# A two-layer graph convolution on one core: a third bank and buffer in the edge loop, shorter gathered blocks, and a reordered start

## The chip, the cores and the metric

The kernel runs on one core of a Trainium2 chip. The metric is the device time of one execution in microseconds (us); lower is better. Engines are named PE (TensorE, matrix products), DVE (VectorE), ACT (ScalarE), POOL (GpSimd, which here issues the indirect DMAs) and SP (which issues the plain DMAs).

## The reference

Two graph convolutions over 18,750 nodes and 300,000 random edges, then one output row per request (512 x 200 requests):

```python
def gcn_conv(x, W, b, src, dst, n):
    h = x @ W
    deg = jnp.zeros((n,), h.dtype).at[dst].add(1.0) + 1.0
    dinv = jax.lax.rsqrt(deg)
    norm = dinv[src] * dinv[dst]
    agg = jax.ops.segment_sum(h[src] * norm[:, None], dst, num_segments=n)
    return agg + h * (dinv * dinv)[:, None] + b
src, dst = (edge_index[0], edge_index[1])
h = gcn_conv(emb, W1, b1, src, dst, NTOKEN)
nodes = gcn_conv(h, W2, b2, src, dst, NTOKEN)
return nodes[input.reshape(-1)].reshape(b_, l_, NINP)
```

The node rows are 64 numbers wide. No nonlinearity stands between the layers, so both weight matrices are multiplied into one at the start.

## The kernel before

Nodes lie in 147 blocks of 128. Node rows are kept as three bfloat16 parts (192 columns) whose sum is the float32 value.

*Start.* SP loads both sides of the edges, the weights, requests and embeddings. DVE makes constants, waits for the weights (L1315), copies the weight product out of PSUM (L1317 to L1324), and then takes the targets apart (L1328 to L1333). A histogram of the targets, one-hots by DVE times one-hots on PE, gives the degrees. DVE then builds a sort key for each edge (L1353 to L1363), cell numbers (L1366 to L1383) and signs.

*Sort.* DVE sorts all edges by key with exchanges; PE transposes between the passes. Meanwhile PE and ACT multiply the embeddings by the weights. ACT ranks the cells in the sorted line.

*The layers.* Each layer runs over the same edges, in 490 batches (NB) of four tiles (BT) of 128 edges. The first 120 target blocks are covered by cells: 40 superblocks (SPE) of three blocks, each against 49 windows of three source blocks. For each tile of 128 edges PE first *gathers* (L1134): three matmuls with source one-hots pick the source rows out of the table in SBUF into a PSUM bank. ACT copies that bank into a buffer (`grow`, L980). PE then *scatters* (L1199): three matmuls with target one-hots add the rows into the sums of the superblock. A half batch is two tiles, one PSUM bank and one copy by ACT. There are two such banks (`pg`, psum 0 and 1), two `grow` buffers and two buffers of target one-hots (`dwin`). DVE makes the target one-hots, four instructions a batch (L1774), and the source one-hots, three instructions for two batches (`s_build`, L1679), in two slots.

The order is written out by hand and is the same for both layers. In batch j PE waits for DVE's target one-hots (`d_ready`), works the planned tiles of the batch (`z_tiles`), and then for each half h waits for ACT's copy (`evac`), gathers half h of batch j+1 and scatters half h of batch j. DVE, at the top of batch j, waits until batch j-2 is scattered (`ymm`, L1767), takes finished sums out, and makes one-hots; `s_build` comes last.

*Gathered blocks.* The last 27 blocks (ZB) and edges that overflow their cell come another way. POOL gathers 128 rows of the table in DRAM by an indirect DMA (L829) into a ring of 18 tiles; DVE makes one one-hot per tile (L1758), and PE adds the tile up in bank 6 (L1165). Each block takes 18 tiles (ZT), the last one 10 (ZLAST), padded with a row of zeros. A function of due times (`planned`, L469) gives each batch its tiles; there are 598 a layer, 478 of them for blocks.

*Guests.* Bank 7 (`pt`) serves in layer 0 to turn cell rows (L1104), for two lists (L1219, L1223), and for late sums of 12 superblocks (L1182).

*Output.* In layer 1 SP stores finished node rows, and POOL gathers them for the requests (L780, L785) and scatters them to the output (L794), placed between the tiles by `moves` (L545).

A check that a block or cell overflowed (`flag`) leads to a repair path (`If(many >= 1)`), which rebuilds everything edge by edge.

Of the kernel before, what the change touches and what calls it, by code (L numbers as in the profile page):

```python
# [62 lines left out]
ZT, ZLAST = 18, 10  # L63
# [13 lines left out]
UR = 4  # L77

# [43 lines left out]
def gcn_program(nc, r_input, emb, w1, b1, w2, b2, edges, out):  # L122
# [9 lines left out]
    with ctx:  # L132
# [51 lines left out]
        oh = sb("oh", [P, 2, (P + BLOCKS) * HH], BF16)  # L184
        steps_oh = sb("steps_oh", [P, 2, P * HH], BF16)

        ONE_HALF = (P + BLOCKS) * HH
        halves = [oh[:, 0, :], oh[:, 1, :], raw[:, 4 * EC:4 * EC + ONE_HALF // 2].bitcast(BF16)]
        grow = steps_oh[:, :, 0:BT * ROW]
        dwin = oh[:, :, :].rearrange("p h e -> p (h e)")[:, 0:2 * BT * SUP * P].rearrange("p (s t e) -> p s t e", s=2, t=BT)  # L190
# [79 lines left out]
        pg = psum[0:2]  # L270
        py = [psum[2:4], psum[4:6]]
        pz, pt = psum[6], psum[7]

        emb_in = sem("emb_in")
        edge_in = sem("edge_in")
# [72 lines left out]
        setup_mm = sem("setup_mm")  # L348
        node_tr = sem("node_tr")
# [119 lines left out]
        def planned(layer):  # L469
# [13 lines left out]
            for j in range(NB):  # L483
# [94 lines left out]
        def prep_steps(j):  # L578
            return [(name, g) for g in range(1, GT) for name, after in (("begin", 0), ("rel", 4), ("dst", 6))
                    if prep_at(g) + after == j]  # L580

        assert prep_at(EARLY) - 3 > RANKED + 1
        PREPARED = prep_at(GT - 1) + 6
        LIST_AT = PREPARED + 3
        assert LIST_AT + LIST_STEP * 17 + 8 < LISTED - 8, (LIST_AT, LISTED)

# [16 lines left out]
        def _(sp):  # L603
            for n, side in ((1, dst_raw), (0, src_raw)):
                sp.dma_start(side[:, 0:EFULL], edges[n][0:EFULL * P].rearrange("(p j) -> p j", p=P)).then_inc(edge_in, 16)
# [3 lines left out]
            sp.dma_start(b2r[:, :], b2.rearrange("(a f) -> a f", a=1).to_broadcast([P, F])).then_inc(w_in, 16)  # L609
            sp.dma_start(req[:, :], r_input.rearrange("a b -> (a b)").rearrange("(p t) -> p t", p=P)).then_inc(req_in, 16)  # L610
            sp.wait_ge(const, 1)
            for n, side in ((1, dst_raw), (0, src_raw)):
                sp.dma_start(side[0:EREST, EFULL:EFULL + 1],
                             edges[n][EFULL * P:EDGES].rearrange("(p a) -> p a", a=1)).then_inc(edge_in, 16)
# [286 lines left out]
        def _(act):  # L901
            act.wait_ge(nlo_ready, 1)
# [71 lines left out]
            for layer in range(2):  # L974
                for j in range(NB + LAG):
                    if j < NB:
                        act.wait_ge(ymm, layer * NB + j - 1 + FREE)
                        for h in range(2):
                            act.wait_ge(gmm, 2 * layer * NB + 2 * j + h + 1)
                            act.activation(grow[:, j % 2, h * 2 * ROW:(h + 1) * 2 * ROW], pg[h][:, 0:2 * ROW],  # L980
# [19 lines left out]
        def _(pe):  # L1000
# [8 lines left out]
            pe.wait_ge(const, 3)  # L1009
# [18 lines left out]

            pe.wait_ge(hist_oh, 1)
# [70 lines left out]
            def turn_cells(g):  # L1100
                pe.wait_ge(cell_in[g % 2], 16 * (g // 2 + 1))
                if g:
                    pe.wait_ge(lanes_ready, g)
                pe.transpose(pt[:, 0:P], cell_row[:, g % 2, 0:P], ident[:, :]).then_inc(cell_tr, 1)  # L1104
# [3 lines left out]
            for n in range(ZT):  # L1108
                h = n // (ZT // 2)
                mm = pe.transpose(psum[5 + h][:, (n - h * (ZT // 2)) * ZB:(n + 1 - h * (ZT // 2)) * ZB],  # L1110
                                  z_rows[0:ZB, n * P:(n + 1) * P], ident[0:ZB, 0:ZB])
                if n % (ZT // 2) == ZT // 2 - 1:
# [3 lines left out]
            for layer in range(2):  # L1116
# [13 lines left out]
                def gather(j, t, k):  # L1130
# [3 lines left out]
                    mm = pe.matmul(pg[t // 2][:, t % 2 * ROW:(t % 2 + 1) * ROW], s_oh[:, j // 2 % 2, k, e:e + P],  # L1134
# [18 lines left out]
                def z_tiles(j):  # L1153
# [21 lines left out]
                    if mini:  # L1175
                        pe.wait_ge(flag_ready, 1)
                        if MINI[layer][j] != LATE[0]:
                            pe.wait_ge(mini_out, LATE.index(MINI[layer][j]))
# [742 lines left out]
```

## Time and profile before

| | |
|---|---|
| median of 3 runs | 3841.2 us (3839.72 to 3849.22) |
| profiled execution | 3840.76 us |
| its span, first to last instruction | 3838.6 us |
| busy PE, DVE, ACT, POOL | 2847.1, 3039.5, 1378.2, 1610.0 us |
| mean granted TensorE clock | 0.876 of full |

The span is what the trace shows; the profiled execution's own time is 2.2 us longer. Layer 0 begins at about 1049 us and ends at about 2322; layer 1 follows and its last matmul is at 3769. Matmuls are pipelined and their ends are modelled, so a busy PE is not PE at its peak; spans on POOL are rough. A wait is put down to the releaser that the profile infers from semaphore events; "issue" is time in which the engine waited for nothing that the profile shows, and "remote", or "another core or an unknown queue", stands for a releaser that is not in the trace.

### The profile page before, as it was taken

What the parts mean: (1) busy time and instruction counts of PE and PEld (TensorE: products, weight loads), DVE (VectorE), ACT (ScalarE), POOL (GpSimd) and SP (SyncE); (2) the same over time, 40 slices, a digit from 0 to 9 for tenths busy, and PEclk for the clock granted to TensorE, in tenths of its full rate; (3) what the DMA queues carried; (4) which work ended last, traced back from release to release, by engine and by line L of the source; (5) the groups of instructions that cost most, each with busy time, mean ns of one, the idle gap of its engine ahead of it and who ended that gap; (6) DMA issues with size and microseconds to landing.
All of it is one profiled execution on the core that took longest, in us unless ns stands there. A gap on an engine that the chain in (4) does not pass through costs nothing.

```text
span 3838.6 us, 76903 instructions
## 1 busy us (share of the span) xinstructions
PE 2847.1 (74%) x28710; PEld 2567.7 (67%) x28710; DVE 3039.5 (79%) x8825; ACT 1378.2 (36%) x3222; POOL 1610.0 (42%) x1465
## 2 busy tenths in 40 slices
PE   7996534431267888999999996789888888888950
PEld 6885223221167778888889886788887777777850
DVE  8999999999768998888888885677676766666840
ACT  6774212210343333444444442333333333333420
POOL 2000000000155544655555553566565566656445
PEclk9998666655589999999999998899899999999975
DMA  3000000001123322333333334345444333223311
GB/s 80 0 0 0 25 13 13 17 12 3 33 68 82 81 76 77 92 86 87 88 89 93 84 85 131 101 122 139 120 133 125 86 76 78 76 71 78 82 44 19
DMA packets 222545, 265.53 MB, mean 69 GB/s; under 512 B 117035, under 2 KB 129595, under 8 KB 221931
## 3 DMA queue, kind: packets, MB, share of 16 engines
q1 hardware_dynamic: 175654, 192.44, 17.4%
q0 software_dynamic: 46560, 68.64, 9.3%
q8 instruction: 211, 3.46, 0.4%
q14 instruction: 120, 0.98, 0.1%
HBM read 209.13 MB, written 52.07 MB: 68 GB/s over the span
## 4 chain that ended last, share of the span: by engine, by line
PE 50%; DVE 35%; another core or an unknown queue 6%; issue 4%; ACT 2%; POOL 1%; DMA 1%; SPq 1%; DVEq 0%; POOLq 0%; ACTq 0%
PE ps L1134 19%; PE ps L1199 18%; PE ps L1019 8%; DVE oh L1774 8%; DVE keys L1449 6%; DVE keys L1450 6%; DVE keys L1679 4%; DVE zoh L1758 2%; PE ps L1165 2%; PE ps L1170 1%; PE ps L1085 1%; ACT steps_oh L980 1%; DVE arena L1685 1%; DVE keys L1464 1%
## 5 line engine op out<-in xcount | busy, mean ns | idle before, releaser
L829 POOL DMA_INDIRECT zring<-table,sidx x1196 | 1333.1, 1115 | 1039.4 <-PE ps L1165 587.8
L980 ACT ACTIVATE steps_oh<-ps 128x384 bf16<-128x384 f32 x1960 | 947.7, 490 | 1729.0 <-PE ps L1134 1270.0
L1134 PE MATMUL ps<-arena,keys 128*128 128x192 bf16 x11760 | 1340.3, 252 | 269.3 <-issue 139.6
L1199 PE MATMUL ps<-steps_oh,oh 128*128 128x192 bf16 x11760 | 1337.9, 251 | 30.5 <-ACT steps_oh L980 19.7
L1134 PEld LDWEIGHTS ps<-arena,keys 128*128 128x128 bf16 x11760 | 1016.0, 100 | 331.9 <-issue 191.0
L1774 DVE TENSOR_SCALAR oh<-io_h,dl 128x384 bf16<-128x384 int16 x3920 | 1011.4, 320 | 85.4 <-remote 52.3
L1199 PEld LDWEIGHTS ps<-steps_oh,oh 128*128 128x128 bf16 x11760 | 1034.0, 100 | 41.2 <-ACT steps_oh L980 20.1
L1679 DVE TENSOR_SCALAR keys<-keys,lanes 128x1024 bf16<-128x1024 int16 x1470 | 627.4, 481 | 17.4 <-DMA keys<-srel 12.9
L1758 DVE TENSOR_SCALAR zoh<-io_h,dl 128x128 bf16<-128x128 int16 x956 | 224.7, 262 | 299.1 <-PE ps L1199 157.4
L749 POOL DMA_INDIRECT arena<-line,row_i x17 | 18.0, 1059 | 1002.0 <-DVEq L1520 997.5
L1085 PE MATMUL ps<-ident,keys 128*128 128x128 f32 x464 | 101.5, 412 | 317.1 <-DVE keys L1450 312.6
L1085 PEld LDWEIGHTS ps<-ident,keys 128*128 128x128 f32 x464 | 93.2, 222 | 333.7 <-DVE keys L1450 328.8
L1165 PE MATMUL ps<-zring,zoh 128*128 128x192 bf16 x956 | 195.7, 253 | 101.5 <-DVE oh L1774 75.6
L908 ACT ACTIVATE steps_oh<-colf,arena 128x128 bf16<-128x128 f32 x784 | 240.3, 389 | 79.0 <-PE ps L1019 78.9
L1449 DVE TENSOR_TENSOR keys<-keys 128x1280 f32<-128x1280 f32 (+4 forms) x212 | 247.6, 1168 | 17.0 <-ACT keys L951 9.2
L1283 DVE TENSOR_TENSOR oh<-iorep,arena 128x1024 bf16<-128x1024 bf16 (+1 forms) x392 | 259.5, 723 | 0.4 <-DVE arena L1333 0.4
L1450 DVE TENSOR_TENSOR keys<-keys 128x1280 f32<-128x1280 f32 (+4 forms) x212 | 246.3, 1162 | 0.0
L1019 PE MATMUL ps<-oh 128*128 128x147 bf16 x1568 | 231.2, 314 | 0.3 <-DVE oh L1283 0.3
L1019 PEld LDWEIGHTS ps<-oh 128*128 128x128 bf16 x1568 | 173.2, 118 | 40.8 <-DVE oh L1283 17.7
L1165 PEld LDWEIGHTS ps<-zring,zoh 128*128 128x128 bf16 x956 | 86.4, 99 | 150.7 <-DVE oh L1774 111.8
L1761 DVE TENSOR_SCALAR ooh<-io_h,dl 128x384 bf16<-128x384 int16 x240 | 76.8, 328 | 133.2 <-remote 83.3
L951 ACT ACTIVATE keys<-ps 128x512 f32<-128x512 f32 x70 | 41.4, 597 | 315.2 <-PE ps L1085 315.2
(263 smaller groups left out, 1697.2 us busy)
## 6 DMA issues: line engine op xcount, KB each, us to landing
keys<-srel SPq DMA_DIRECT2D x490, 256.0 KB
out<-res SPq DMA_DIRECT2D x50, 512.0 KB
zring<-table,sidx POOLq DMA_INDIRECT x1196
table<-arena SPq DMA_DIRECT2D x19, 384.0 KB, 2.8
table<-sgn_l SPq DMA_DIRECT2D x40, 144.0 KB
nodes<-arena SPq DMA_DIRECT2D x40, 96.0 KB
arena<-in_L_rec_edge_index SPq DMA_DIRECT2D x2, 1171.5 KB, 6.6
arena<-nodes,oidx POOLq DMA_INDIRECT x108
```

Source lines behind the costliest of these rows:

```text
L829: pool.indirect_dma_start(out=zring[:, i % RING, :], out_offset=None, in_=rows_of, in_offset=bass.IndirectOffsetOnAxis(ap=sidx[:, col:col ...
L980: act.activation(grow[:, j % 2, h * 2 * ROW:(h + 1) * 2 * ROW], pg[h][:, 0:2 * ROW], ACT.Copy).then_inc(evac, 1)
L1019: mm = pe.matmul(bank[:, 0:BLOCKS], lane[:, t // TT, :, t % TT] if steps is None else stp[:, t, :], blk[:, t // TT, :, t % TT], start=Fals ...
L1134: mm = pe.matmul(pg[t // 2][:, t % 2 * ROW:(t % 2 + 1) * ROW], s_oh[:, j // 2 % 2, k, e:e + P], xtab[:, (w * WIN + k) * ROW:(w * WIN + k + ...
L1165: pe.matmul(pz[:, 0:ROW], zoh[:, u, :], zring[:, u, :], start=False, stop=(n == (ZT if blk < ZB - 1 else ZLAST) - 1)).then_inc(zmm, 1)
L1199: mm = pe.matmul(sums(sl, k), dwin[:, j % 2, t, k * P:(k + 1) * P], grow[:, j % 2, t * ROW:(t + 1) * ROW], start=False, stop=(w == CELLS - ...
L1283: dve.tensor_tensor(o.rearrange("p (s j t) -> p s j t", s=HH // TT, t=TT), iorep[:, 0:m, :].unsqueeze(1).to_broadcast([P, HH // TT, m, TT] ...
L1449: dve.tensor_tensor(b[:, :, 0, :], a[:, :, 0, :], a[:, :, 1, :], ALU.min).then_inc(k_stage, 1)
L1450: dve.tensor_tensor(b[:, :, 1, :], a[:, :, 0, :], a[:, :, 1, :], ALU.max).then_inc(k_stage, 1)
L1679: made = dve.tensor_scalar(s_oh[:, p % 2, k, :], srow[:, p % 2, :], lanes[:, k:k + 1], None, ALU.is_equal)
L1758: dve.tensor_scalar(zoh[:, place[item], :], io_h[:, 0:P], dl[:, col:col + 1], None, ALU.is_equal)
L1774: made = dve.tensor_scalar(dwin[:, j % 2, t, :], io_h[:, off:off + SUP * P], dl[:, c:c + 1], None, ALU.is_equal)
```

## The change

Four things change together.

- *Three banks and three buffers in the layers.* Halves take banks 0, 1 and 7 in turn, as `bank_plan` lays out ahead of time; the guests of bank 7 become guests of whichever of the three was used longest ago, and hold it for four batches. PE gathers three halves ahead (AHEAD). `grow` and `dwin` have three buffers (DEEP). DVE at the top of batch j waits until batch j-3 is scattered and takes out the sums of batch j-3. `s_build` gets a wait of its own for the gathers that used the slot. The target step of a cell row comes one batch later, and the wait before the next gathered block is one batch longer.
- *17 and 9 tiles* for the gathered blocks in place of 18 and 10.
- *Targets first.* SP loads the targets, then the weights, then the rest of the targets, and only then the sources, requests and embeddings. There are separate semaphores for the two sides.
- *Weights by ACT.* The weight product is copied out of PSUM by ACT, and DVE makes its cell numbers before it waits for the targets.

The diff, cut to its core:

```diff
-ZT, ZLAST = 18, 10
+ZT, ZLAST = 17, 9
+ZH = -(-ZT // 2)
...
+DEEP = 3
+AHEAD = 3
...
-        grow = steps_oh[:, :, 0:BT * ROW]
-        dwin = oh[:, :, :].rearrange("p h e -> p (h e)")[:, 0:2 * BT * SUP * P].rearrange("p (s t e) -> p s t e", s=2, t=BT)
+        grow = grow_t[:, 0:DEEP * BT * ROW].rearrange("p (s e) -> p s e", s=DEEP)
+        dwin = oh[:, 0:DEEP * BT * SUP * P].rearrange("p (s t e) -> p s t e", s=DEEP, t=BT)
...
-                        wait_until = j + 3
+                        wait_until = j + 2 + DEEP - 1
...
+        def bank_plan(layer):
+            last = {bank: (0, 0, ("half", -1)) for bank in (0, 1, 7)}
...
+            def take(j, who, until):
+                nonlocal count
+                bank = min((b for b in last if last[b][1] <= j), key=lambda b: last[b][0])
+                before = last[bank][2]
+                count += 1
+                last[bank] = (count, until, who)
+                return bank, before
+            for x in range(AHEAD):
+                half_at.append(take(0, ("half", x), 0))
+            for j in range(NB):
+                for guest in guests_at(layer, j):
+                    guest_at[guest] = take(j, guest, j + 4)
+                for x in (2 * j + AHEAD, 2 * j + AHEAD + 1):
+                    if x < 2 * NB:
+                        half_at.append(take(j, ("half", x), 0))
+            return half_at, guest_at
...
         @block.sync
+            edges_in(1, dst_raw, dst_in)
             sp.dma_start(w1s[:, :], w1).then_inc(w_in, 16)
...
+            sp.wait_ge(const, 1)
+            rest_in(1, dst_raw, dst_in)
+            edges_in(0, src_raw, src_in)
+            rest_in(0, src_raw, src_in)
             sp.dma_start(req[:, :], ...)
...
         @block.scalar
+            act.wait_ge(setup_mm, 1)
+            act.wait_ge(w_in, 64)
+            act.activation(w1t[:, 0:F], psum[6][:, 0:F], ACT.Copy).then_inc(w_turned, 1)
...
+            act.activation(c12[:, :], psum[4][:, 0:F], ACT.Copy).then_inc(w_made, 1)
...
-                        act.wait_ge(ymm, layer * NB + j - 1 + FREE)
+                        act.wait_ge(ymm, layer * NB + j + 1 - DEEP + FREE)
...
         @block.tensor
-            pe.wait_ge(const, 3)
+            pe.wait_ge(w_turned, 3)
...
+            pe.wait_ge(w_made, 3)
             pe.wait_ge(hist_oh, 1)
...
+                def gather_half(x):
+                    bank_free(*HALF_BANK[layer][x][1])
+                    if x and x % 4 == 0:
+                        pe.wait_ge(s_ready, layer * NPAIR + FREE + x // 4 + 1)
+                    for t in (x % 2 * 2, x % 2 * 2 + 1):
+                        for k in range(WIN):
+                            gather(x // 2, t, k)
+                for x in range(AHEAD):
+                    gather_half(x)
...
                         pe.wait_ge(evac, 2 * layer * NB + 2 * j + h + 1 + FREE)
-                        if j + 1 < NB:
-                            for t in (2 * h, 2 * h + 1):
-                                for k in range(WIN):
-                                    gather(j + 1, t, k)
+                        if 2 * j + h + AHEAD < 2 * NB:
+                            gather_half(2 * j + h + AHEAD)
...
         @block.vector
-            dve.wait_ge(setup_mm, 1)
-            dve.wait_ge(w_in, 64)
-            dve.tensor_copy(w1t[:, 0:F], psum[6][:, 0:F])
...
-            dve.wait_ge(edge_in, 64)
...
+            dve.wait_ge(dst_in, 32)
...
+            dve.wait_ge(src_in, 32)
             key_a, key_b = key_t
...
                 def s_build(p):
                     dve.wait_ge(srow_in[p % 2], ...)
+                    if p >= 2:
+                        dve.wait_ge(gmm, 2 * layer * NB + 4 * p - 4)
...
-                    dve.wait_ge(ymm, layer * NB + j - 1 + FREE)
-                    taken_out(j - 2, j - 1)
+                    dve.wait_ge(ymm, layer * NB + j + 1 - DEEP + FREE)
+                    taken_out(j - DEEP, j + 1 - DEEP)
```

## Rows read from the trace of the kernel before

**Rows 1.** Stretches: busy us (and instructions) of each engine, clock, DMA share, GB/s

```profile
1049.00:1536.00 487.00, 391.15 (x4260) 361.57 (x4261) 401.45 (x1487) 182.27 (x377) 261.27 (x248) 0.94 0.30 77
1536.00:2322.00 786.00, 725.46 (x8493) 691.39 (x8491) 679.05 (x2539) 336.35 (x740) 444.58 (x379) 1.00 0.35 87
2400.00:3552.00 1152.00, 976.32 (x10624) 908.77 (x10624) 808.06 (x2981) 394.22 (x819) 704.74 (x644) 0.94 0.38 101
3645.00:3775.00 130.00, 60.81 (x633) 55.98 (x631) 43.29 (x154) 24.40 (x50) 64.56 (x65) 0.70 0.15 39
```

**Rows 2.** Chain of waits by line: 1536 to 2322, then 2400 to 3552

```profile
by line: PE ps L1199 28.5%; PE ps L1134 27.2%; DVE oh L1774 13.6%; DVE keys L1679 7.7%; issue 3.2%; DVE zoh L1758 2.8%; another core or an unknown queue 2.8%; PE ps L1165 2.6%; PE ps L1170 2.4%; DVE arena L1685 1.7%; DVE arena L1725 1.6%; D
...
by line: PE ps L1134 30.5%; PE ps L1199 27.9%; another core or an unknown queue 11.1%; DVE oh L1774 8.4%; issue 4.6%; DVE keys L1679 4.0%; PE ps L1165 3.1%; ACT steps_oh L980 2.2%; DVE zoh L1758 2.2%; PE ps L1170 2.1%; DVE arena L1685 1.3%;
```

**Rows 3.** Waits of PE, 1536 to 2322: us in total, times, longest

```profile
PE ps L1165 <- DVE oh L1774: 16.9, 34, 1.7
PE ps L1134 <- issue: 14.5, 17, 1.8
PE ps L1134 <- ACT steps_oh L980: 11.0, 11, 2.7
```

**Rows 4.** Waits of PE, 2400 to 3552

```profile
PE ps L1134 <- issue: 70.4, 65, 5.9
PE ps L1134 <- ACT steps_oh L980: 49.0, 49, 3.6
PE ps L1165 <- DVE oh L1774: 20.2, 30, 3.2
...
PE ps L1170 <- DVE oh L1774: 8.6, 14, 1.2
```

**Rows 5.** Waits of DVE, 1049 to 1536

```profile
DVE zoh L1758 <- remote: 34.4, 12, 14.4
DVE zoh L1758 <- PE ps L1199: 23.7, 22, 4.7
```

**Rows 6.** Timeline, 2836.3 to 2841.2: start us, us, engine, line [idle before <-releaser]

```profile
2836.49 0.66 PE L1134 MATMUL ps<-arena,keys 128*128 128x192 bf16 x6
2836.84 0.26 DVE L1758 TENSOR_SCALAR zoh<-io_h,dl 128x128 bf16<-128x128 int16 x1 [1.09 <-PE ps L1199]
...
2837.48 0.66 PE L1134 MATMUL ps<-arena,keys 128*128 128x192 bf16 x6
...
2840.53 0.49 ACT L980 ACTIVATE steps_oh<-ps 128x384 bf16<-128x384 f32 x1 [1.67 <-PE ps L1134]
...
2841.08 0.34 PE L1134 MATMUL ps<-arena,keys 128*128 128x192 bf16 x2 [0.99 <-issue]
```

**Rows 7.** Timeline, the start and the cell numbers

```profile
4.51 0.92 SPq L613 DMA_DIRECT2D arena<-in_L_rec_edge_index  x2
...
7.37 0.15 DVE L1312 TENSOR_TENSOR diff<-ident 128x1 f32<-128x1 f32 x1
...
13.02 0.34 PE L1008 MATMUL ps<-ident,w1s 64*128 64x64 f32 x1 [13.02 <-DMA b2r<-in_L_rec_b]
...
15.94 1.38 DVE L1328 TENSOR_SCALAR keys<-arena 128x2352 int32<-128x2352 int32 x1
...
362.02 0.18 DVE L1367 TENSOR_SCALAR group<-cell 128x17 int32<-128x17 int32 x1
...
364.51 0.15 DVE L1383 CAST odd<-odd_i 128x1 f32<-128x1 int32 x1
```

**Rows 8.** DMA issues by line: count, KB each, median us to landing

```profile
arena<-in_L_rec_edge_index SPq DMA_DIRECT2D x2, 1171.5 KB, 6.6
...
arena<-in_L_rec_edge_index SPq DMA_DIRECT2D x2, 0.4 KB, 9.4
```

**Rows 9.** Groups of POOL's instructions: 1536 to 2322, then 2400 to 3552

```profile
L829 POOL DMA_INDIRECT zring<-table,sidx x379 | 445.1, 1175 | 312.9 <-PE ps L1165 195.0 <-issue 54.3 <-PE ps L1170 30.6
...
L829 POOL DMA_INDIRECT zring<-table,sidx x532 | 586.2, 1102 | 411.7 <-PE ps L1165 218.4 <-issue 93.4 <-remote 53.3
```

More of the change, by code:

```diff
@@ L1101, in turn_cells, with bank_free @@
                 pe.wait_ge(cell_in[g % 2], 16 * (g // 2 + 1))
+                bank, before = GUEST_BANK[0][("turn", g)]
                 if g:
-                    pe.wait_ge(lanes_ready, g)
-                pe.transpose(pt[:, 0:P], cell_row[:, g % 2, 0:P], ident[:, :]).then_inc(cell_tr, 1)
+                    bank_free(*before)
+                pe.transpose(psum[bank][:, 0:P], cell_row[:, g % 2, 0:P], ident[:, :]).then_inc(cell_tr, 1)
+            def bank_free(what, n):
+                if what == "half" and n >= 0:
+                    pe.wait_ge(evac, 2 * layer * NB + n + 1 + FREE)
+                if what == "turn":
+                    pe.wait_ge(lanes_ready, n + 1)
+                if what == "mini":
+                    pe.wait_ge(mini_out, n + 1)
+                if what == "over":
+                    pe.wait_ge(o_sources, 1)
+                if what == "flag":
+                    pe.wait_ge(flag_ready, 1)
             turn_cells(0)
@@ L1176, in z_tiles @@
                         pe.wait_ge(flag_ready, 1)
-                        if MINI[layer][j] != LATE[0]:
-                            pe.wait_ge(mini_out, LATE.index(MINI[layer][j]))
+                        bank, before = GUEST_BANK[layer][("mini", LATE.index(MINI[layer][j]))]
+                        bank_free(*before)
+                        pt = psum[bank]
                         ring = [rows_in(item) for item in mini]
@@ L1204, in _ @@
                 pe.wait_ge(s_ready, layer * NPAIR + FREE + 1)
-                for t in range(BT):
-                    for k in range(WIN):
-                        gather(0, t, k)
+                def gather_half(x):
[7 more added lines that the diff above has]
+                    gather_half(x)
                 for j in range(NB):
@@ L1218, in _ @@
                             pe.wait_ge(lanes_ready, GT)
-                            pe.transpose(pt[:, 0:OT], o_list[0:OT, :], ident[0:OT, 0:OT]).then_inc(o_tr, 1)
+                            bank, before = GUEST_BANK[0][("over", 0)]
+                            bank_free(*before)
+                            pe.transpose(psum[bank][:, 0:OT], o_list[0:OT, :], ident[0:OT, 0:OT]).then_inc(o_tr, 1)
                         if j == LIST_AT + LIST_STEP * 17 + 6:
@@ L1222, in _ @@
                             pe.wait_ge(o_sources, 1)
-                            pe.matmul(pt[:, 0:1], ones[:, :], bad_h[:, :], start=True, stop=True).then_inc(bad_mm, 1)
+                            bank, before = GUEST_BANK[0][("flag", 0)]
+                            bank_free(*before)
+                            pe.matmul(psum[bank][:, 0:1], ones[:, :], bad_h[:, :], start=True, stop=True).then_inc(bad_mm, 1)
                     z_tiles(j)
```

123 lines of the change are left out of this document (73 added, 50 removed).

## The prediction, made before the changed kernel ran

> **What bounds the kernel now.** I read the table of stretches first, then the chain of waits by stretch, the lists of waits of PE and DVE, the timeline, and the groups by line of POOL. Nothing is one-sided in the two layers, which take some 2,700 of the 3838.6 us of span. Early in layer 0 DVE is the busiest engine (401 of 487 us); late in layer 0 PE is (725 of 786) with DVE close behind (679); in layer 1 PE has 976 of 1152, DVE 808, and the granted clock is 0.94 instead of 1.00 [rows 1]. So no engine is full and all wait for each other. The chain says the same: late in layer 0 it runs 56% in the two matmul lines and 21% in the two largest DVE lines, and in layer 1 there are 11% more in an untraced releaser [rows 2].
>
> How they wait is in the lists. PE's waits are of two kinds. Before a gather (L1134) it waits for ScalarE's copy out of a PSUM bank. Those waits are named ACT or "issue"; the latter too I take for the copy, because in the timeline the matmul put down to "issue" begins 0.06 us after a copy ends (2840.53 + 0.49, then 2841.08) [rows 6]. Before a gathered tile (L1165, L1170) it waits for DVE's one-hots. Late in layer 0 the first kind is 14.5 + 11.0 us in 28 waits, the second 16.9 us in 34 [rows 3]; in layer 1 they are 70.4 + 49.0 us in 114 and 20.2 + 8.6 us in 44 [rows 4]. Early in layer 0 it is DVE that waits for PE's sums, 34.4 + 23.7 us in 34 waits [rows 5].
>
> Why copies are late: a half batch is 6 gather and 6 scatter matmuls, 0.99 us from one gather to the next (2836.49, 2837.48). The copy of the second begins at 2840.53, about 2.5 us after that gather's part of it, half, has ended; a copy takes 0.49 [rows 6]. With two banks PE can run two halves ahead, and when a copy comes 2.5 us late both are used up. The Trainium skill says (Perfetto Trace Analysis, "Tensor Engine Instruction (MATMUL, LD_WEIGHTS)") that the profiler estimates a matmul's end and that the semaphore goes out only once PSUM has acknowledged. The trace agrees so far as ACT's start here lies behind the recorded end; no row shows the acknowledgement.
>
> **The change, part by part.**
>
> Start. DVE ends its constants at 7.52 and then waits for weights: PE's transpose is released at 13.02 by the landing of b2r, and DVE gets to the targets at 15.94 [rows 7]. Now ScalarE makes the copies and DVE does the cell numbers first (2.64 us of tiny links, at 362.02 to 364.66 before), so it is ready at 10.2. It must still wait for the targets: their rest is issued past const as before, but with one 1171 KB load ahead of it and not two. Landing takes 9.4 us for the rest and 6.6 for a whole side [rows 8]. The rests were issued at 4.51 [rows 7]; with two issues fewer ahead I take 4.4, which gives 11.0 (with 6.6) to 13.8 (with 9.4). I take 11, nearer to the load that is still ahead of it, so DVE starts about 5 us sooner, and the 2.64 us are gone from their old place, where all waits for DVE: **-8 us** (bounds -4.5 and -8.4). ScalarE's six copies and PE's wait for them cost nothing: they run before PE's first histogram matmul, whose one-hots stand behind five passes of DVE over the targets, 1.38 us each [rows 7]. Without that cover they would cost what the old wait did, up to 5 us. Sources, requests and embeddings now stand behind SP's wait for const, which is over by 4.51 at the latest, and are wanted only behind the histogram, hundreds of microseconds later.
>
> Tiles. 27 blocks with 17 tiles (the last with 9) make 54 gathered tiles fewer, 27 a layer. Each costs POOL 1.10 to 1.18 us [rows 9] and 0.30 between issues, DVE 0.26 for a one-hot and PE one matmul, a sixth of 0.49 [rows 6]. On the path lies at most DVE's 0.26, so 54 x 0.26 = 14; at the least 0. **-6 us**. It relieves POOL by 27 x 1.4 = 38 us in layer 1.
>
> Three banks. A gather now goes out three halves ahead, so a copy has one more half, 0.99 us, before PE misses it. The wait of the gather for its bank is the wait for half x-3, for which the scatter of the same step waits anyway: nothing. In layer 0 the guests (15 turned cell tiles, 12 late sums, two lists) hold a bank for four batches each, some 116 of 490 batches with the old slack. Three buffers for ScalarE's rows and DVE's windows give DVE one more batch, 2 us, before it waits for PE or PE for it. Moving the target step a batch later and the wait between blocks a batch longer costs nothing: both lie behind that lead.
>
> What that gives I work out from the waits, taking their lengths as exponentially spread (an assumption): of waits of mean m, a slack s leaves m exp(-s/m).
> - Early layer 0: of 58.1 us in DVE, one wait is 14.4 and one 4.7, longer than the lead; of the 39 left I take **-35**.
> - Late layer 0: 25.5 us in 28 waits, mean 0.91, leaves 0.31 each: -17. The DVE kind, mean 0.5 against 2 us: all, -17. Another 18 us of PE's idle time stand in no large row; a third: -6. **-40** together.
> - Layer 1: 119.4 us in 114 waits, mean 1.05, leaves 0.41: -73. DVE kind 28.8 us, mean 0.65: -27. With fewer gaps the granted clock rises; from 0.94 to 0.97 is 3% of 976, -29. I give 29 back to POOL, which then stands nearer to its own rate. **-100** (bounds: 0, and all idle time, 1152 - 976 = 176, with 29 for the clock).
>
> Bounds for layer 0: 0, and 61 (all PE idle late) + 67 (all DVE idle early but for those two waits). POOL is not the cap: 704.7 busy in 644 instructions with 0.30 between is 898 of 1152 in layer 1 [rows 1]. A gather takes 1175 ns where DVE is 86% busy and 1102 where it is 70% [rows 9]; with 23 tiles fewer in this stretch (32 us) and 0.073 us more for each of 509, POOL needs 898 - 32 + 37 = 903. The Trainium skill says (SBUF — State Buffer, "Who interferes with whom") that a VectorE instruction in a two-port mode locks GpSimd out for its whole length; by that rule this change slows its own gathers as DVE idles less. The two gather times agree with it. The tail does not move: from 3645 on POOL has 65 instructions in 130 us, with PE down to 61, and the span ends 64 us later [rows 1].
>
> Sum: 8 + 6 + 35 + 40 + 100 = 189 us, from 3838.6 to 3649.6 of span; 2.2 us lie around it (3840.8 in all, against a median of 3841.2): **3652 us**.
>
> **The rivals.**
> - *Layer 1 gives nothing.* As PE quickens, POOL issues back to back, and where it does so now (3645 to 3775) PE has 61 of 130 us [rows 1]. If the releases come later as POOL comes denser, they eat the third bank. For it: the 11% of the chain [rows 2]. Against: POOL has a fifth of the stretch left. 3841 - 89 = 3752.
> - *All slack is recovered.* 8 + 6 + 67 + 61 + 176 + 29 = 347: 3494. Against it: waits of 2.5 us and more outlast one half.
> - *Depth does nothing*, because the waits come from engines that are behind on average and not by turns. Only start and tiles stay: 3827. Against: no engine is at 95%.
> - *Slower.* With gathers three halves ahead PE wants DVE's source one-hots half a batch sooner, and they are the last thing DVE does in a batch; there are still two slots of them, and DVE now waits there for PE to leave the old one. If DVE is not ahead, each of 490 pairs of batches costs up to 0.99 us of a PE that is held in order. At a quarter of that, with none of the depth's gain, 14 off and 121 on: 3948. It makes the kernel slower by 0.3% from 0.05 us a pair. Against: DVE's other buffers now let it come a batch sooner, twice that half.
>
> **How the numbers follow.** A measurement of this kernel can tell about 0.3% (11.5 us) from no change. My forecast, with its own range 3590 to 3715, has a chance of 0.56; layer 1 without gain (3715 to 3790) 0.20; all recovered (3490 to 3590) 0.12; depth without effect 0.06, half of it within 0.3%; slower 0.06. Leaving out the lower half of the third and the last two, the range is 3550 to 3785. Faster 0.91, same 0.03, slower 0.06.
>
> **What would show it.** The first target instruction of DVE near 11 us and the sort about 8 us earlier; 1142 gathered tiles, not 1196; PE's waits before gathers in layer 1 down from 119 to about 45 us; PE busy over 90% there; POOL's gathers nearer to 1175 ns; the tail of some 194 us from the last large store unchanged. Wrong if the clock stays at 0.94, if PE's waits move to the source one-hots, or if a block overflows: 17 tiles hold 2176 edges, and one with that many sends the kernel through its repair path at many times the cost. In the reference's drawn edges the fullest of these blocks has 2154 and the last 1040 of 1152, so I give that no chance of its own.

## The result, and the profile after

Over eight executions each, the changed kernel took 3785.5 us (3775.0 to 3799.4) and the kernel before 3845.0 (3838.3 to 3856.1): 0.985 of the time before, 95% interval 0.983 to 0.987. The direction held, the size did not: some 59 us of the 189 forecast, half a microsecond above the range. The profiled execution took 3772.8 us, with a span of 3771.0 against 3838.6.

Stretches of the changed kernel, cut at the same places of the program as [rows 1] (the last one from where the burst of output gathers begins), with the same columns:

```profile
1040.00:1527.00 487.00, 399.72 (x4306) 371.72 (x4307) 404.10 (x1497) 184.40 (x384) 258.19 (x240) 0.93 0.30 77
1527.00:2287.00 760.00, 724.76 (x8428) 703.35 (x8425) 665.56 (x2504) 331.15 (x732) 473.15 (x360) 0.97 0.36 88
2365.00:3510.00 1145.00, 1013.27 (x10899) 937.84 (x10898) 823.12 (x3036) 397.02 (x839) 709.36 (x635) 0.93 0.38 102
3573.00:3771.00 198.00, 69.82 (x642) 56.73 (x639) 42.49 (x150) 24.19 (x50) 101.49 (x104) 0.64 0.15 31
```

PE is busier in all three, as meant, but the granted clock did not rise: 0.93, 0.97 and 0.93 against 0.94, 1.00 and 0.94. In layer 1 PE issues 10,899 matmuls in 1145 us, 9.52 per us, against 9.22 before; it is busy 88% of the stretch, not over 90.

The gather line's instructions, layer 0 and layer 1 of the changed kernel, then of the kernel before (count, duration in ns, first and last start):

```profile
L1212 PE MATMUL ps<-arena,keys x5880: 242/246/368, 1040.5 to 2284.6; 128*128 128x192 bf16 x196
L1212 PE MATMUL ps<-arena,keys x5880: 242/246/368, 2305.7 to 3699.4; 128*128 128x192 bf16 x196
```

```profile
L1134 PE MATMUL ps<-arena,keys x5880: 242/246/368, 1049.3 to 2321.1; 128*128 128x192 bf16 x196
L1134 PE MATMUL ps<-arena,keys x5880: 242/246/368, 2340.3 to 3736.3; 128*128 128x192 bf16 x196
```

The burst of output gathers begins at 3573.26, before at 3644.94. So the 67.6 us of span come from the start (8.8), layer 0 (1271.8 to 1244.1, 27.7) and layer 1 up to that burst (1304.6 to 1267.6, 37.0); the step between the layers takes 1.9 more and the tail 4.1 more (193.7 to 197.7).

Waits of PE in the changed kernel, 1527 to 2287, then 2365 to 3510 (us in total, times, longest), to be held against [rows 3, 4]:

```profile
PE ps L1212 <- issue: 18.8, 28, 3.1
PE ps L1278 <- issue: 8.0, 19, 0.9
...
PE ps L1212 <- ACT grow_t L1041: 2.0, 5, 0.8
...
PE ps L1240 <- DVE oh L1860: 0.3, 1, 0.3
```

```profile
PE ps L1212 <- issue: 66.5, 148, 1.2
PE ps L1278 <- issue: 46.7, 89, 1.1
PE ps L1212 <- ACT grow_t L1041: 5.0, 11, 1.0
```

The waits for VectorE's one-hots are gone, and those that name ScalarE are down from 49.0 to 5.0 us. But "issue" stays, in twice as many and shorter pieces, and it now stands before the scatter line L1278 as well, which had no such row before. The timeline shows what these pieces are. Start of the burst of output gathers, changed kernel:

```profile
3596.39 0.94 POOL L832 DMA_INDIRECT arena<-nodes,oidx  x1 [0.30 <-issue]
3596.68 0.32 PE L1212 MATMUL ps<-arena,keys 128*128 128x192 bf16 x1 [1.11 <-issue]
3597.64 0.94 POOL L832 DMA_INDIRECT arena<-nodes,oidx  x1 [0.30 <-issue]
3598.09 0.10 PEld L1212 LDWEIGHTS ps<-arena,keys 128*128 128x128 bf16 x1 [2.73 <-issue]
3598.80 0.32 PE L1212 MATMUL ps<-arena,keys 128*128 128x192 bf16 x1 [1.79 <-issue]
3598.89 0.94 POOL L832 DMA_INDIRECT arena<-nodes,oidx  x1 [0.30 <-issue]
3599.50 0.10 PEld L1212 LDWEIGHTS ps<-arena,keys 128*128 128x128 bf16 x1 [1.30 <-issue]
3600.14 0.94 POOL L832 DMA_INDIRECT arena<-nodes,oidx  x1 [0.30 <-issue]
3600.19 0.32 PE L1212 MATMUL ps<-arena,keys 128*128 128x192 bf16 x1 [1.07 <-issue]
```

A group of six gather matmuls waits for nobody between its first and its last (but for the table, in the first 25 halves of layer 1), and takes 0.49 us. Here its matmuls come singly, 1.4 and 2.1 us apart, while GpSimd issues a gather every 1.25 us. PE's own stream is held up, and no buffer can help that. The clock pays as well: after a stand from 1689 to 1692 the groups of six take 0.96 us in place of 0.49, at a granted clock of 0.50 (1692.3 to 1700), the lower of its two levels; from 1660 to 1689 it was 1.00. The other face of it is the late release, here late in layer 0:

```profile
1683.87 0.94 POOL L881 DMA_INDIRECT zring<-table,sidx  x1 [0.30 <-issue]
...
1685.11 0.95 POOL L881 DMA_INDIRECT zring<-table,sidx  x1 [0.30 <-issue]
...
1686.01 0.66 PE L1212 MATMUL ps<-arena,keys 128*128 128x192 bf16 x6
...
1686.36 0.94 POOL L881 DMA_INDIRECT zring<-table,sidx  x1 [0.30 <-issue]
...
1691.67 0.49 ACT L1041 ACTIVATE grow_t<-ps 128x384 bf16<-128x384 f32 x1 [3.78 <-remote]
1691.74 1.28 DVE L1764 TENSOR_SCALAR keys<-keys,lanes 128x1024 bf16<-128x1024 int16 x3 [1.08 <-remote]
1692.27 0.78 PEld L1212 LDWEIGHTS ps<-arena,keys 128*128 128x128 bf16 x6 [3.28 <-issue]
```

The matmuls recorded from 1686.01 to 1686.67 are the half that ScalarE copies at 1691.67: 5 us late, in a run of seven gathers at 1.25 us. VectorE is let go in the same moment, and PE's weight loads, its lead used up, stand for 3.28 us.

I counted both faces in every trace. A copy is late if it starts over 1 us after the last matmul of its half ended. A stand is a gap of over 0.45 us between the starts of two matmuls: at the head of a group of six (a wait can do that) or inside one (nothing in the program can, with the exception above); its length is counted less the 0.08 us that one matmul takes. Of all late copies, 56 of 349 in the kernel before and 142 of 481 in the changed one begin with ScalarE busy right up to their start, so some are late behind other work of ScalarE. In the kernel before, copies are late in two of the 156 + 348 + 307 halves of its three stretches that end while GpSimd is at the first indirect gather or scatter of a run (issues with under 0.45 us between them), in 0.42 to 0.58 of those that end at the third or fourth, and in 0.75 to 0.85 at the fifth to seventh.

| kernel | of the time before | layer 0, us | layer 1, us | late copies, layer 0 / 1 | stands at heads, layer 1, us | stands inside, layer 1, us |
|---|---|---|---|---|---|---|
| before | 1 | 1271 | 1395 | 122 / 227 | 242 | 0 |
| changed | 0.985 | 1243 | 1393 | 151 / 330 | 88 | 183 |
| two slots, two ahead | 0.994 | 1281 | 1401 | 103 / 209 | 244 | 0 |
| three slots, two ahead | 0.992 | 1258 | 1426 | 134 / 244 | 315 | 2 |
| no row gathers | 0.878 | 1125 | 1149 | 8 / 46 | 48 | 54 |
| the same, two slots | 0.897 | 1172 | 1181 | 4 / 37 | 98 | 2 |
| 18 and 10 tiles | 0.997 | 1270 | 1438 | 180 / 354 | 95 | 218 |
| fill 128 x 1 | 0.991 | 1251 | 1453 | 219 / 330 | 102 | 207 |
| fill 128 x 128 | 0.974 | 1219 | 1384 | 161 / 331 | 105 | 151 |
| fill 128 x 256 | 0.966 | 1262 | 1355 | 32 / 130 | 77 | 85 |
| the same, two slots | 0.984 | 1289 | 1343 | 8 / 94 | 157 | 1 |
| two chained fills | 1.008 | 1271 | 1452 | 6 / 50 | 47 | 61 |
| fill by layer | 0.959 | 1239 | 1349 | 186 / 176 | 78 | 92 |

Layer times run from the end of the first half's gathers to that of the last, in one execution each and on several chips (the kernel before ran in 3845 to 3884 us on them), so the ratio is the measure and a layer's time can be off by a few per cent: the changed kernel's second profile, on the last chip, has 1267 and 1441 us at a ratio of 0.987. The end of layer 1 lies in the burst of output gathers: from the first half to half 931 of 980 it took 1305.4 us before and 1268.2 changed, and the last 48 halves 89.8 and 124.7, so that the column shows no gain.

What a stand at a head waits for can be told as well. In layer 1 of the kernel before, 121 of the 133 stands before gathers (176 of 194 us) end within 0.15 us of the end of the copy that they wait for, and every one of these copies is late. In the changed kernel 44 such stands are left, 29 us. So the third half did cover late copies; the stands inside groups are new.

### The profile page after: what moved, and what is told of

Its sections match the earlier page's. It is cut to its first block, busy times and chain, and to the rows that moved or that the text cites. A ratio compares the mean times of both kernels' runs of the same rounds, so it can differ in the third digit from the quotient of the medians.

```text
span 3771.0 us, 78925 instructions
## 1 busy us (share of the span) xinstructions
PE 2877.4 (76%) x28655; PEld 2595.9 (69%) x28655; DVE 3019.6 (80%) x8765; ACT 1368.6 (36%) x3228; POOL 1622.3 (43%) x1411
## 4 chain that ended last, share of the span: by engine, by line
PE 64%; DVE 23%; issue 7%; ACT 1%; another core or an unknown queue 1%; POOL 1%; SPq 1%; DMA 1%; DVEq 0%; POOLq 0%; ACTq 0%
PE ps L1212 26%; PE ps L1278 25%; PE ps L1081 8%; DVE keys L1528 6%; DVE keys L1529 6%; DVE oh L1860 2%; PE ps L1243 2%; DVE keys L1764 2%; PE ps L1248 1%; PE ps L1148 1%; DVE keys L1543 1%; DVE keys L1544 1%; POOL out L846 1%; DVE keys L1568 1%
## 5 line engine op out<-in xcount | busy, mean ns | idle before, releaser
L881 POOL DMA_INDIRECT zring<-table,sidx x1142 | 1350.4, 1183 | 964.0 <-PE ps L1243 500.2
L1212 PE MATMUL ps<-arena,keys 128*128 128x192 bf16 x11760 | 1375.5, 253 | 237.0 <-issue 142.2
L1041 ACT ACTIVATE grow_t<-ps 128x384 bf16<-128x384 f32 x1960 | 937.6, 490 | 1679.2 <-PE ps L1212 1151.9
L1278 PE MATMUL ps<-grow_t,oh 128*128 128x192 bf16 x11760 | 1377.8, 253 | 101.6 <-issue 99.0
L1212 PEld LDWEIGHTS ps<-arena,keys 128*128 128x128 bf16 x11760 | 1026.3, 100 | 317.3 <-issue 245.0
L1278 PEld LDWEIGHTS ps<-grow_t,oh 128*128 128x128 bf16 x11760 | 1037.8, 101 | 150.6 <-issue 138.9
L1764 DVE TENSOR_SCALAR keys<-keys,lanes 128x1024 bf16<-128x1024 int16 x1470 | 630.1, 483 | 92.8 <-DMA keys<-srel 33.3
L1844 DVE TENSOR_SCALAR zoh<-io_h,dl 128x128 bf16<-128x128 int16 x902 | 209.5, 261 | 260.8 <-remote 127.1
L969 ACT ACTIVATE grow_t<-colf,arena 128x128 bf16<-128x128 f32 x784 | 240.4, 389 | 78.8 <-PE ps L1081 78.8
L1243 PE MATMUL ps<-zring,zoh 128*128 128x192 bf16 x902 | 183.5, 253 | 9.9 <-issue 8.0
L832 POOL DMA_INDIRECT arena<-nodes,oidx x88 | 88.1, 1001 | 92.5 <-DMA nodes<-arena 66.3
```

Source lines behind the costliest of these rows:

```text
L881: pool.indirect_dma_start(out=zring[:, i % RING, :], out_offset=None, in_=rows_of, in_offset=bass.IndirectOffsetOnAxis(ap=sidx[:, col:col ...
L969: last_step = act.activation(steps_oh[:, s, t * P:(t + 1) * P], colf[:, :], ACT.Sign, bias=nlo[:, bass.ds(i * (HU * HH) + ((3 * s + 2) * H ...
L1041: act.activation(grow[:, (layer * NB + j) % DEEP, h * 2 * ROW:(h + 1) * 2 * ROW], psum[HALF_BANK[layer][2 * j + h][0]][:, 0:2 * ROW], ACT. ...
L1212: mm = pe.matmul(bank[:, t % 2 * ROW:(t % 2 + 1) * ROW], s_oh[:, j // 2 % 2, k, e:e + P], xtab[:, (w * WIN + k) * ROW:(w * WIN + k + 1) * ...
L1243: pe.matmul(pz[:, 0:ROW], zoh[:, u, :], zring[:, u, :], start=False, stop=(n == (ZT if blk < ZB - 1 else ZLAST) - 1)).then_inc(zmm, 1)
L1278: mm = pe.matmul(sums(sl, k), dwin[:, (layer * NB + j) % DEEP, t, k * P:(k + 1) * P], grow[:, (layer * NB + j) % DEEP, t * ROW:(t + 1) * ROW],
```

## The experiments

The expectations weigh two theories. Theory A: when GpSimd issues gathers back to back, TensorE's results are released late to the other engines. Rival C: the lateness is TensorE's own, of its instruction stream or its clock, whatever GpSimd does.

**What the depth is worth.** Two slots and two halves ahead, the rest of the change kept:

```
-DEEP = 3
-AHEAD = 3
+DEEP = 2
+AHEAD = 2
```

> The changed kernel with two slots and two halves ahead, as before; the targets' earlier load and the 17 and 9 tiles stay. Both theories take the start at -6 to -8 us and the tiles at 0 to -10, so 3822 to 3838 us: the depth itself is then worth about 40 to 50 us. If the depth did nothing and the tiles made the gain, this runs as the changed kernel does, near 3786.

Measured 0.994 (0.992 to 0.996). Start and tiles give 0.6% (23 us), the third slot on top of them 0.9% (35 us).

**Rows left out.** GpSimd gathers the first 18 tiles of rows in layer 0 and no more, none in layer 1; the sums are made of what lies in the ring.

```
+                    if layer or i >= RING:
+                        continue
                     pool.indirect_dma_start(
                         out=zring[:, i % RING, :], out_offset=None, in_=rows_of,
...
-                    pe.wait_ge(gathered[i % RING], 16 * (i // RING + 1 + ring_used(layer, i % RING)))
+                    pe.wait_ge(gathered[i % RING], 16)
```

> All row gathers by GpSimd in the two layers after the first 18 are left out; TensorE multiplies the same number of tiles, with the rows that lie there, so the sums are not the reference's. Theory A, that TensorE's releases reach the other engines late when GpSimd issues gathers back to back: the lateness goes, TensorE runs near the 1184 matmuls per 100 us of its best stretch, the layers lose 185 and about 220 us, and the time is 3300 to 3450 us. Rival C, that the lateness is TensorE's own (its instruction stream, its clock): 3650 to 3786.

Measured 0.878 (0.877 to 0.880), 3406 us. Its stretch and PE's waits in layer 1, 2250 to 3200:

```profile
2250.00:3200.00 950.00, 945.07 (x11390) 939.35 (x11388) 836.43 (x3181) 429.48 (x879) 153.25 (x112) 1.00 0.32 99
```

```profile
PE ps L1214 <- issue: 2.9, 7, 0.9
PE ps L1214 <- DVE keys L1766: 1.4, 1, 1.4
```

With the same matmuls, PE is full, the clock is 1.00, its upper level, throughout, and the waits are gone. PE's instruction stream is the same, so the hold does not come from it; rival C falls. The leaving out also takes away the waits for landings and the traffic, so it shows the size of what gathers cost here, not that all of it is the hold. One more rival, that the gathers' traffic holds up the loading of TensorE's instructions, the kept trace speaks against: of the changed kernel's 276 stands inside groups 42 have a packet of the larger instruction queue (q8) under way in them or in the 1 us before, 15%, against 23% of stretches of the same lengths taken at random.

The same with two slots and two halves ahead (both edits):

> Two slots and two halves ahead, and the row gathers after the first 18 left out, as in the kernel without rows. If GpSimd's crowding ate the depth's gain (theory A), the third slot is worth more here than the 1% it was worth with gathers: 0.895 to 0.925 of the time before, against 0.878 with depth. If the depth is worth little by itself, 0.878 to 0.888.

Measured 0.897 (0.895 to 0.898), 3485 us. Without gathers the third slot is worth 1.8% of the time before, twice what it is worth with them.

**Fills between gathers.** After each row gather GpSimd fills a scratch tile, and the next gather waits for it:

```
+        space = sb("space", [P, 256], BF16)
...
                         in_offset=bass.IndirectOffsetOnAxis(ap=sidx[:, col:col + 1], axis=0)).then_inc(gathered[i % RING], 16)
+                    pool.memset(space[:, :], 0.0).then_inc(spent, 1)
+                    pool.wait_ge(spent, layer * NI + i + 1)
```

> After each row gather GpSimd fills a scratch tile of 128 x 256 bf16, and the next gather waits for it, so gathers follow at 1.6 to 1.8 us in place of 1.25 at the closest. Theory A: fewer runs of three and more, fewer late releases, 3660 to 3750 us. Rival C: nothing is gained, and GpSimd, some 60% busy in layer 1, falls behind: 3786 to 3900.

Measured 0.966 (0.964 to 0.969). GpSimd in layer 1:

```profile
2601.43 0.33 POOL L886 MEMSET space<- 128x256 bf16 x1
2602.03 0.95 POOL L883 DMA_INDIRECT zring<-table,sidx  x1 [0.27 <-POOL space L886]
2602.99 0.33 POOL L886 MEMSET space<- 128x256 bf16 x1
2603.59 0.95 POOL L883 DMA_INDIRECT zring<-table,sidx  x1 [0.27 <-issue]
```

Gathers go at 1.55 us at the closest; from 2610 to 2650 they follow 1.55 to 1.72 us apart without a break, and no copy there is over 0.4 us late. Of the 94 stands inside groups that are left, 87 begin with two or more output gathers or scatters, which have no fill between them, in the 8 us before. More work on GpSimd made the kernel faster. It has a price, in VectorE's groups of the whole run, this kernel and then the changed one:

```profile
L1864 DVE TENSOR_SCALAR oh<-io_h,dl 128x384 bf16<-128x384 int16 x3920 | 1189.4, 364 | 74.4 <-remote 59.2 <-PE ps L1282 15.2
```

```profile
L1860 DVE TENSOR_SCALAR oh<-io_h,dl 128x384 bf16<-128x384 int16 x3920 | 1005.5, 318 | 89.9 <-PE ps L1278 81.6 <-remote 6.0 <-issue 1.5
```

The one-hots went from 318 to 364 ns. The Trainium skill (SBUF — State Buffer, "Who interferes with whom") has VectorE in a two-port mode and GpSimd shut each other out of a shared pair of ports; this agrees. The same section says that TensorE never waits on anyone. That is about the memory's ports; TensorE's stands inside its groups, while GpSimd issues gathers, are not shown to come from them.

With the tile of 128 x 1, and of 128 x 128:

> As the spaced kernel, with a scratch tile of 128 x 1 in place of 128 x 256, so that GpSimd holds no memory port for long (VectorE was 290 us busier with the long fills, and set 56% of the chain). Theory A, back-to-back gathers make TensorE's releases late and a small gap ends that: 0.93 to 0.96 of the time before, at or under the spaced kernel's 0.966. Rival: it was the pace and not the gap, and gathers every 1.4 us are as bad as every 1.25: 0.97 to 0.99.

> A fill of 128 x 128 between row gathers in place of 128 x 256: gathers at about 1.4 to 1.45 us, VectorE slowed half as much. Between the short fill (1.33 us, 0.991) and the long (1.55 us, 0.966): 0.962 to 0.985 if the pace decides.

Measured 0.991 (0.989 to 0.992) and 0.974 (0.972 to 0.976). Gathers went at 1.33 and 1.44 us at the closest. So a gap alone is not it, and the rival of the first of these two holds: 1.33 us is no better than 1.25, and each step to 1.44 and 1.55 gains. The long fill with two slots and two halves ahead:

> The spaced kernel (a fill of 128 x 256 between row gathers) with two slots and two halves ahead. Theory A: the third slot regains what crowding took, 1.5 to 2% against the 0.9% it was worth without the fills, so 0.980 to 0.988 of the time before, against 0.966 with three. Rival: the fill helps any depth alike, and the third slot is worth 0.9% or less: 0.966 to 0.976.

Measured 0.984 (0.982 to 0.986): with gathers held to 1.55 us the third slot is worth 1.8%, as without gathers.

**Two and three chained fills of 128 x 1**, each waiting for the one before; at row gathers, then also after the output gathers and scatters issued among them, then three, then two with two slots:

```
+            def pause():
+                for _ in range(2):
+                    pool.memset(space[:, :], 0.0).then_inc(spent, 1)
+                    fills[0] += 1
+                    pool.wait_ge(spent, fills[0])
```

> After each row gather two fills of a 128 x 1 tile, the second waiting for the first and the next gather for the second: gathers at 1.6 to 1.7 us, as in the spaced kernel, and a port held for 0.2 us in place of 0.33 to 0.5. Theory A, TensorE's releases fall behind only when gathers come closer than some 1.5 us: late releases as rare as in the spaced kernel (32 in layer 0), VectorE not slowed, 0.945 to 0.965 of the time before. Rival: the spaced kernel gained by its long fill itself, and this one stays at 0.98 to 0.99 as the short fill did.

> The same two fills, also after the gathers and scatters of the output rows that are issued among layer 1's row gathers. Theory A: less lateness in the last third of layer 1 than in the kernel before it, 0.93 to 0.955 of the time before. If GpSimd's pace itself is short there, no better than it: 0.955 to 0.98.

> Three fills at the same places: gathers no closer than about 2.0 us. Layer 1 issues some 660 gathers and scatters, 2.0 us each is 1320 us: the lateness goes, but GpSimd's pace sets the layer. 0.955 to 1.0 of the time before.

> As the kernel with two fills everywhere, with two slots and two halves ahead. Theory A: with the crowding gone the third slot is worth what it was worth without rows, some 1.8%, so 0.950 to 0.975 of the time before. Rival: with two slots each late release stalled TensorE at once, and the gap gives as much or more here.

Measured 1.008 (1.004 to 1.011), 1.025 (1.021 to 1.030), 1.083 (1.078 to 1.088) and 1.011 (1.007 to 1.015). All four expectations missed. The gathers came at 1.82 us with two fills, not at 1.65, and at 1.98 with three. Late copies are nearly gone (6 and 50 in the first), as theory A has it, and the time is worse, because GpSimd now sets it. The chain of waits of the first, 2400 to 3700:

```profile
by line: POOL zring L891 37.6%; issue 24.7%; POOL space L831 14.0%; POOL arena L842 4.3%; POOL out L856 4.0%; PE ps L1223 3.8%; DMA zring<-table,sidx 3.7%; PE ps L1289 3.7%; another core or an unknown queue 2.3%; POOLq L890 0.5%; PE ps L125
```

So GpSimd's pace has two walls: at 1.33 us and under TensorE is held in full, at 1.44 and 1.55 less and less, and at 1.8 us the rows come late. Why the third slot costs 1.4% in this regime (1.025 against 1.011) I did not find out.

**Other ways to slow the gathers.** A gather waits for the landing of the one two before:

```
                     pool.wait_ge(zmm, layer * NI + i + 1)
+                    if i >= 2:
+                        u = (i - 2) % RING
+                        pool.wait_ge(gathered[u], 16 * ((i - 2) // RING + 1 + ring_used(layer, u)))
```

> A row gather waits until the gather two before it has landed (about 3 us after issue), so no run of gathers goes faster than about 1.5 us each. Theory A: 3680 to 3760 us. Rival C: 3786 to 3900, the more so as gathers wait for landings that bulk transfers hold up.

Measured 1.025 (1.022 to 1.028), worse than either theory had it. Late copies fell in layer 0 to 42, but 17% of the chain is now landings, and the gap did not come either: some gathers still follow at 1.25 us. Plain transfers go with late landings (in the drained kernel below, a gather's last packet ends 2.2 us after its start where next to nothing else moved in its first 2 us, and 3.1 us where over 300 KB did, medians); with two gathers in flight GpSimd has little to make that good with. A drain (`pool.drain()`) after each gather:

> GpSimd's queue is drained after each row gather, with no fill, so VectorE meets no other user of its port; the next gather is then issued only when the one before it has left the engine. If that opens a gap of 0.2 to 0.5 us, gathers go at 1.45 to 1.75 us: theory A (the pace of the gathers decides) has 0.95 to 0.97 of the time before. If the gap is under 0.1 us, the changed kernel's 0.98 to 0.99.

Measured 1.460 (1.455 to 1.465), against both expectations: half of the gathers came 3.2 to 3.9 us apart. A gather's last packet ends 2.2 us after its start, and the next gather begins 1.1 us behind that packet (medians): the drain waits for the landing, and not only for GpSimd's own part of 0.94 us. No copy of layer 0 was late, and the rows set the pace. Eight empty instructions after each gather:

> Eight empty instructions of GpSimd's sequencer after each row gather, and no fill. If these take time between gathers, theory A has 0.93 to 0.97 of the time before; if the sequencer runs them while the gather still executes, gathers stay 1.25 us apart and the time is the changed kernel's, 0.98 to 0.99.

Measured 0.982 (0.978 to 0.985). The trace has 78,925 instructions, as many as the changed kernel's, and gathers at 1.25 us: it shows none of the empty ones, and I take this as the changed kernel a second time.

**Tiles.** `ZT, ZLAST = 18, 10` in the changed kernel:

> The changed kernel with 18 and 10 tiles for the blocks gathered by GpSimd, so 54 gathers, matmuls and one-hot tiles more. By TensorE's and VectorE's work alone 6 us over the changed kernel (0.986 to 0.988 of before). Theory A adds the lateness of 54 more gathers: up to 0.995.

Measured 0.997 (0.995 to 0.998), beyond what either theory gave: 54 gathers cost 1.0 to 1.2% here, 37 to 45 us, and 1.5% against the kernel with empty instructions on the same chip. Read the other way, start and third slot without the shorter blocks give 0.3%, some 13 us, and the start alone is some 9 of them: with the old blocks the third slot is worth next to nothing.

**Only the third slot.** `AHEAD = 2` with `DEEP = 3`:

> The changed kernel with three slots for the copies and windows, and gathers two halves ahead in place of three. In the changed kernel TensorE stands still inside groups of six matmuls that wait for no one (276 gaps over 0.45 us), in the two-slot kernel nowhere. Theory A': these holds are where TensorE's own stream is stopped once it has gone as far ahead as three halves let it; with two halves ahead the gaps go back to the heads of the gather groups, the holds inside vanish, and the time is the two-slot kernel's less what the third slot gives VectorE: 0.984 to 0.994 of the time before. Rival: the holds come with the third slot of windows, and stay.

Measured 0.992 (0.989 to 0.994). PE's waits, 2400 to 3500:

```profile
PE ps L1212 <- issue: 111.5, 96, 4.4
PE ps L1212 <- ACT grow_t L1041: 46.7, 37, 4.5
...
PE ps L1278 <- issue: 1.3, 3, 0.5
```

The waits are back at the heads, and the stands inside groups are gone. They are what TensorE meets once three halves of lead let it go on while its results are late.

**The best version.** The fill, 128 x 128 in layer 0 and 128 x 256 in layer 1, and the changed kernel on the same chip:

```
-                    pool.memset(space[:, :], 0.0).then_inc(spent, 1)
+                    pool.memset(space[:, 0:(128, 256)[layer]], 0.0).then_inc(spent, 1)
```

> The changed kernel with a fill after each row gather, 128 x 128 in layer 0 and 128 x 256 in layer 1: layer 0 took 1219 us with the one and layer 1 1355 us with the other. If the two are independent, 43 us less than the spaced kernel: 0.952 to 0.960 of the time before. If layer 1's start carries layer 0's gain off, 0.962 to 0.968.

> The changed kernel itself once more, on the same chip, as the measure for the one before: 0.980 to 0.989 of the time before.

Measured 0.959 (0.957 to 0.961), 3723 us, and 0.987 (0.985 to 0.989), 3833 us. It beats both kernels, by 4.1 and 2.9%. Its layer 1, 2360 to 3465:

```profile
2360.00:3465.00 1105.00, 982.48 (x10916) 910.39 (x10914) 959.46 (x3046) 404.80 (x843) 874.90 (x1141) 0.97 0.39 106
```

PE does in 1105 us what took 1145, at a clock of 0.97, with GpSimd busy 875 us in place of 709.

## Why the prediction missed

- **Start, -8 us: right.** VectorE's first target instruction begins at 10.36 us (11 forecast), the layers 8.8 us sooner. ScalarE's copies end at 13.91, before the first one-hots at 17.90:

```profile
10.36 1.39 DVE L1424 TENSOR_SCALAR keys<-arena 128x2352 int32<-128x2352 int32 x1
...
13.69 0.22 ACT L962 ACTIVATE c<-ps 128x64 f32<-128x64 f32 x1
...
17.90 2.66 DVE L1372 TENSOR_TENSOR oh<-iorep,arena 128x1024 bf16<-128x1024 bf16 x4 [0.36 <-DVE arena L1429]
```

- **Tiles, -6 us (0 to 14): too small.** With two slots they and the start give 23 us, so the tiles some 14; under three slots 37 to 45. The working priced a gather by the work of three engines. That its larger price is what it does to TensorE's stream is argued from the counts: with the old tiles layer 1 has 354 late copies in place of 330, and 218 us of stands inside groups in place of 183.
- **Layer 0, -75 us: 28 came, tiles included.** The kind that waits for one-hots vanished late in layer 0 as worked out. Before gathers 18.8 + 2.0 us stayed of 25.5 (some 8 were forecast), 8 us stand newly before scatters, and the clock fell from 1.00 to 0.97, a loss that no term had. Early in layer 0 VectorE's waits fell from 58.1 to 44.3 us, but near the end of that stretch the same halves are done only 4 to 8 us sooner than the start explains, where 35 were forecast. There PE's waits moved to VectorE's source one-hots: 31.6 us in 20 waits, in the kernel before 9.1 in one. In the changed kernel, 1040 to 1527 (DVE, then PE), and before, 1049 to 1536:

```profile
DVE zoh L1844 <- remote: 26.1, 7, 15.8
DVE zoh L1844 <- PE ps L1278: 18.2, 15, 4.3
...
PE ps L1212 <- DVE keys L1764: 31.6, 20, 9.6
...
PE ps L1134 <- DVE keys L1679: 9.1, 1, 9.1
```

- **Layer 1, -100 us: 37 came.** This is the step that failed. It took the waits of [rows 4] as lateness of a given length, spread around 1.05 us, of which one more half of lead would cover 0.99. At the heads of the groups that is what happened, and more: the stands there fell from 242 to 88 us, those released by a late copy from 176 to 29. But the late results were TensorE's, which is itself held while GpSimd issues; with a longer lead it went on into stands inside its groups, 183 us that were not there before, and copies came later: 330 over 1 us in place of 227. Before gathers 66.5 + 5.0 us of waits stayed of 119.4 (45 forecast), and 46.7 came before scatters. The clock, forecast at 0.97, stayed at 0.93.
- **How much was never there.** Where gathers do not disturb, without them or at 1.55 us, the third slot is worth 1.8% of the time before, some 70 us, not 175. By that measure, of the 140 missing some 105 were never to be had by depth, and 35 went to the gathers' crowding. The split is an estimate: without gathers there are fewer waits to cover (two slots: 98 us of stands at heads in layer 1, with gathers 244).
- **The rival that came nearest** was that layer 1 gives nothing, 3752 us, since releases come later when GpSimd issues back to back. Its mechanism is the one that the runs show; its place was too narrow, since layer 0 and the tiles feel it too. The argument against it, that GpSimd still had a fifth of the stretch free, counted an average; the harm is done in runs of three and more. The slower rival came in kind early in layer 0, where waits for source one-hots rose by some 22 us (with two halves ahead and three slots they are 9.1 us in one wait, so it is the third half that brings them); in layer 1 they are 2.3 us (L1212 behind L1764). Measured 3785.5 lies in the first rival's band, 3715 to 3790; the stated range ends at 3785, although the band that it takes in whole ends at 3790.
- **POOL's gather time** was to near 1175 ns in layer 1; it is 1138 (1102 before), and 1314 in layer 0:

```profile
L881 POOL DMA_INDIRECT zring<-table,sidx x360 | 473.1, 1314 | 265.8 <-PE ps L1243 141.0 <-issue 60.0 <-PE ps L1248 34.1
...
L881 POOL DMA_INDIRECT zring<-table,sidx x523 | 594.9, 1138 | 404.3 <-PE ps L1243 193.3 <-issue 96.3 <-remote 74.1
```

- **The tail**, 194 us, forecast unchanged, took 198.

## What to carry to other kernels

Before a deeper buffer is priced by the waits that it should cover, look at whose lateness they are: if the engine that waits at the end of the loop is the one whose own results come late, depth moves much of the stand to another line and removes little of it. Waits named "issue" and "remote" that begin and end together on several engines are the sign; then look at what a third engine does in that stretch. An engine with time to spare can do harm by its bursts: here giving GpSimd more to do between its gathers was worth more than the whole change.

## What the runs showed of the hardware that was not expected

- TensorE's results and its own stream are held up while GpSimd issues indirect gathers or scatters at 1.25 to 1.33 us each. Of the changed kernel's 276 stands inside groups, 267 end with five to seven such issues in the 8 us before; of moments taken at random 46% do. The commonest distance is 0.7 us (86 of 276), and the 13 over 1.5 us are all of 2.1 or 2.8. Between gathers at 1.55 us there is nearly none of it. What holds TensorE, no row shows, nor whether it is the issuing or the packets that follow it. The Trainium skill (PSUM — Partial Sum Buffer, "Engine vs sequencer instructions") gives TensorE a queue 64 deep; a full queue behind late results would look like the stands, but no run here shows how full it is.
- ScalarE's releases are not late: of 200 stands of PE before gathers in the kernel before, 177 end within 0.15 us of the end of the copy that they wait for.
- A drain of GpSimd's queue waited until the gather had landed: the next one began 1.1 us after its last packet (median), 3.2 to 3.9 us from one to the next in half of the cases.
